# Loading the first four x tiles from ScalarE's DMA queue in a gated linear-attention layer

## What was changed

ScalarE issues the loads of x tiles 0 to 3 as the first four things of its program, into the same slots and with the same semaphores; SyncE skips them and issues from WQ piece 0 on, right behind the identity matrix. Slots, waits and all later loads stay.

```diff
@@ sp_program
         for n, e in enumerate(LOADS):
             i = n % NRING
+            if n < 4:
+                continue
             if n >= NRING:
                 old = LOADS[n - NRING]
@@ act_program
     def act_program(act):
+        for t in range(4):
+            act.dma_start(out=RING[t][:], in_=dx[t * 128:(t + 1) * 128, :]).then_inc(s_ring[t], 16)
         for st in STEPS:
```

## What the kernel has to compute

```python
xn = _layernorm(x)                                   # x: (8, 2048, 1024) f32
q, k, v = silu(xn @ Wq), silu(xn @ Wk), silu(xn @ Wv)     # 16 heads of 64
# linear attention in chunks of 128 tokens, a decaying state kv per head
o = (q k^T * mask) v + lam_q * (q kv);  kv = lam_c * kv + (k * lam_k)^T v
o = layernorm(o) * gamma + beta
s = (o * sigmoid(xn @ Wg1 @ Wg2)) @ Wo
g = silu(xn @ (W + up_aux @ lora_up @ lora_down @ down_aux)^T + b)
y = x + s * g
```

## The kernel as it stood

| | us |
|---|---|
| median of 3 runs | 436.02 (435.55 to 437.63) |
| profiled execution, its own time | 436.95 |
| its span (slowest core; the eight: 430.3 to 435.1) | 435.1 |
| PE busy / PEld busy | 373.1 (86%) / 284.9 (65%) |
| DVE / ACT / POOL busy | 167.7 / 181.7 / 161.7 |

### Its profile

How to read it: one execution, slowest core, us unless ns; L and a number is a source line. 1 busy time by engine, 2 the same in 40 slices (tenths; PEclk the granted TensorE clock), 3 DMA queues, 4 the chain that set the end, 5 groups by cost and what they waited for, 6 DMA issues and landing times.

```text
span 435.1 us, 10428 instructions; the slowest of 8 cores (430.3 to 435.1 us)
## 1 busy us (share of the span) xinstructions
PE 373.1 (86%) x3900; PEld 284.9 (65%) x3900; DVE 167.7 (39%) x239; ACT 181.7 (42%) x365; POOL 161.7 (37%) x188
## 2 busy tenths in 40 slices
PE   0496998646999999799979999799979999899883
PEld 0385844324778758685768768685768677776773
DVE  3500002974245526430646044612735052414622
ACT  0403026121562572627154543637262644535380
POOL 2648660357145135430360316130451226031624
PEclk9998999855999999999999999999989999999998
DMA  7999994447921422410152003310130002000112
GB/s 209 323 276 345 330 327 150 118 151 232 264 109 50 127 117 95 151 50 0 50 139 105 2 2 125 120 50 2 66 129 3 0 2 98 2 2 2 53 70 75
DMA packets 15985, 49.18 MB, mean 113 GB/s; under 512 B 1962, under 2 KB 4138, under 8 KB 15936
## 3 DMA queue, kind: packets, MB, share of 16 engines
q1 hardware_dynamic: 15936, 48.51, 34.9%
HBM read 40.11 MB, written 8.39 MB: 111 GB/s over the span
## 4 chain that ended last, share of the span: by engine, by line
PE 72%; ACT 7%; issue 6%; DVE 5%; DMA 5%; POOL 3%; SPq 1%; DVEq 0%; ACTq 0%; POOLq 0%
PE pr L717 43%; PE pr L727 6%; PE pr L604 5%; ACT ON L584 3%; DMA LDL<-ldownt 3%; DMA RING<-x 2%; PE ps L756 2%; PE po L784 2%; ACT UN L595 2%; PE pr L650 2%; PE pr L642 2%; PE pr L739 1%; PE pr L798 1%; PE po L772 1%; DVE YT L490 1%
## 5 line engine op out<-in xcount | busy, mean ns | idle before, releaser
L881 POOL TENSOR_TENSOR RING<-RING,SG 128x512 f32<-128x512 f32 x28 | 35.8, 1280 | 95.9 <-DVE SG L502 95.8
L467 DVE TENSOR_TENSOR SAB<-ps,MASKT 128x1024 bf16<-128x1024 f32 x32 | 39.1, 1223 | 75.7 <-PE ps L756 75.5
L717 PE MATMUL pr<-XNT,WF 128*128 128x256 bf16 x512 | 60.9, 280 | 5.6 <-DVE WF L457 5.6
L717 PEld LDWEIGHTS pr<-XNT,WF 128*128 128x128 bf16 x512 | 50.6, 100 | 14.3 <-issue 7.1
L595 ACT ACTIVATE UN<-pr,HALF 128x128 bf16<-128x128 bf16 x128 | 46.5, 471 | 18.5 <-PE pr L604 18.5
L717 PE MATMUL pr<-YT,WO 128*128 128x256 bf16 x448 | 53.1, 273 | 0.3 <-DVE YT L490 0.3
L490 DVE SCALAR_TENSOR_TENSOR YT<-TH,UN 128x1024 bf16<-128x1024 f32 x16 | 19.5, 1221 | 85.0 <-ACT UN L595 85.0
L717 PE MATMUL pr<-XNT,WQ 128*128 128x256 bf16 x384 | 48.1, 281 | 0.8 <-ACT XNT L521 0.8
L845 POOL TENSOR_SCALAR VEO<-MVO 128x1 f32<-128x1 f32 x16 | 5.2, 328 | 113.8 <-DVE MVO L421 113.8
L717 PEld LDWEIGHTS pr<-YT,WO 128*128 128x128 bf16 x448 | 42.1, 98 | 7.2 <-issue 1.7
L575 ACT ACTIVATE G<-pr,COLS 128x256 bf16<-128x256 f32 x64 | 26.9, 476 | 43.1 <-PE pr L717 43.1
(11 more groups left out here) (95 smaller groups left out, 515.1 us busy)
## 6 DMA issues: line engine op xcount, KB each, us to landing
RING<-x SPq DMA_DIRECT2D x16, 512.0 KB, 6.5
RING<-xt SPq DMA_DIRECT2D x16, 512.0 KB, 4.9
y<-RING SPq DMA_DIRECT2D x14, 512.0 KB, 2.7
RING<-wq SPq DMA_DIRECT2D x8, 512.0 KB, 11.0
RING<-wk SPq DMA_DIRECT2D x8, 512.0 KB, 14.8
RING<-wv SPq DMA_DIRECT2D x8, 512.0 KB, 14.1
RING<-wt SPq DMA_DIRECT2D x8, 512.0 KB, 10.8
RING<-wo SPq DMA_DIRECT2D x8, 512.0 KB, 5.0
```

The source lines that it names most:

```text
L467: dve.tensor_tensor(out=SAB[:, w * 1024:(w + 1) * 1024], in0=PS[:], in1=MASKT[:, w * 1024:(w + 1) * 1024], op=ALU.mult).then_inc(s_mk, 1)
L717: mm = pe.matmul(bank(st)[:, j * 256:(j + 1) * 256], WS[w][:, k * 1024 + oc * 128:k * 1024 + (oc + 1) * 128], src[:, k * 256:(k + 1) * 256 ...
L881: pool.tensor_tensor(out=acc, in0=acc, in1=SG[n % 2][:], op=ALU.add).then_inc(s_res, 1)
```

## Forecast, written ahead of the run

The prediction took the DMA-fed first 40 us to set the end, through the fourth tile's normalization and the small loads behind it, then mostly TensorE: 436.0 + 1.0 = 437.0 us, range 434.3 to 440.0.

## Timing with the edit

Slower: a run takes 0.92% more time than it did.

| | before | with the change |
|---|---|---|
| median | 436.53 us (6 runs) | 440.18 us (6 runs, 439.34 to 442.02) |
| ratio | 1 | 1.0092, 95% interval 1.0061 to 1.0122 |
| profiled execution, its own time | 436.95 us | 439.34 us |
| its span; slowest core; fastest core | 435.1 us; core 3; 430.3 | 437.8 us; core 0; 431.5 |

The kernel became slower by 0.9%, 3.65 us by the medians; forecast was 437.0 us, with a range to 440.0. One of the runs of before took 493.24 us, a disturbed one: the median of 436.53 counts it, the ratio does not, and without it the median is 436.02 us.

The account below looks back on a forecast made before the run.

Parts of the forecast that it names:

- early WQ pieces serve nobody: First 40 us: GpSimd casts no WQ piece before the four rstd; pieces issued about 1.9 us earlier only share engines with x.
- bytes and half shares: x loads: with half of the traffic, three tiles (3.15 MB) are in at 13.6 us, four (4.2 MB) at 16.5 us.
- The counter-case: Ramp, 1.5 to 10.5 us: at 350 GB/s over 0.5 MB more, loads about 1.5 us earlier, 434.5 us; no own chance.
- First step that failed: Fourth normalization: starts near 19.4 us instead of 17.97, about 1.4 us late.
- Second step that failed: Small loads behind WQ piece 7: land 0.7 to 1.4 us late; 1.0 us added to the total.
- a backlog that has become shorter by the same bytes: DMA queue ahead of the small loads: less left to move, so they land only 0.7 to 1.4 us late.
- a chain of TensorE alone: Behind TensorE's wait for the first WK cast: mostly TensorE work, so nothing gives the lateness back.
- Third step: TensorE before the first WK cast: its 3.7 us wait absorbs the Q projection's later start.

## Review

### Why the kernel became slower, and why the prediction missed

**The main cause.** With x on ScalarE's queue, SyncE's first four WQ pieces are issued at the same time, and the x tiles share the DMA engines with them. All loads go through a ring of eight slots: the x tiles take four, these WQ pieces the other four. The four tiles are needed first, and their ring slots are the ones into which WQ pieces 4 to 7 go. The fourth normalization started at 20.3 us instead of 17.3 (means of the cores), so the slots came free late; the other four slots held WQ pieces that GpSimd casts only after the rstd (the inverse standard deviation) of all four tiles. SyncE waited for a slot with nothing under way, then issued the small loads one by one into an empty queue, and the DMA engines ran dry: 232 GB/s from 18 to 27 us instead of 308, and 0.78 MB less moved by 60 us (means of the cores). At the 320 GB/s and more of that stage (322 on core 0 from 40 to 56 us) this is, as an estimate, 0.78 / 0.32 = 2.4 us for everything that is loaded behind it; ScalarE's first K result came 2.2 us late (52.65 instead of 50.42). Two runs show the two halves. Issuing x tiles and WQ pieces in turn from SyncE alone, without a second queue, took 439.80 us beside 436.30; and the kernel before, with the x tiles and the Q projection on time but WQ pieces 4 to 7 issued as late as with the change, took 439.41 beside 435.95, a ratio of 1.0089 against the change's 1.0092. Over all seven kernels measured the time goes with these bytes: the three that had moved 18.06 MB or more by 60 us took 435.4 to 436.6 us, the four with 17.78 MB or less 438.5 to 440.2.

**What held of the prediction.** It said that early WQ pieces serve nobody and take bandwidth from x, and that is the first half of the mechanism. It put the landing of the fourth tile at 16.5 us, from bytes and half shares; the statistics of it started at 16.9 us on the mean of the cores, right behind its landing. The Trainium skill, page "DMA: Bandwidth & Descriptors", section "Issuing engines are not separate DMA queues", says that transfers run on the same 16 engines and interleave, whoever issues them, and that a second issuer saves only issue time. The traces agree on the sharing: with the change the tiles landed 3 to 4 us apart, just as when one queue had x and WQ in turn. The counter-case, that two issuers would fill the ramp and win 1.5 us, did not come: by 10.5 us the cores had moved 2.17 MB on the mean instead of 2.06. (It had said that the ramp moved only 77 to 298 GB/s; one slice of that stretch has 355.)

**First step that failed: the time before.** The prediction took the fourth normalization to start at 17.97 us, a row of core 3, and to come 1.4 us later. Core 3 was one of two cores that waited for the third tile; on six cores no later tile was waited for beyond the second, and the mean was 17.26 us. And behind the fourth tile's landing the path to its normalization took 3.4 us (17.16 to 20.58 us), not the 2.9 us that I had put. With the fourth tile 0.4 us later than forecast, that makes 3.0 us (17.26 to 20.27), and not 1.4.

**Second step that failed, and the one that counts: the bytes that an empty queue doesn't move.** The prediction let the small loads follow 0.7 to 1.4 us late, "against a backlog that has become shorter by the same bytes", added 1.0 us for this and took the rest for a chain of TensorE alone. The first use of the small loads came 1.45 us late on the mean (32.21 to 33.66), just above the upper end of that. What stood at nothing in the sum is the time in which there is no backlog. With eight slots nothing can be issued until one is free, and the backlog went to zero: core 0's DMA engines were under a tenth busy for 1.35 us between 18 and 27 us, where before they were never under a half. The queue that ran dry did not make its bytes up, as the stage behind was bound by the transfers (the DMA engines of core 0 were 98% busy from 40 to 56 us): the first K result came 2.2 us late, and 0.78 MB were missing by 60 us. The forecast had +1.0 us for the whole; measured were +3.65 us by the medians.

**Third step: TensorE's wait as a cushion.** The prediction let the 3.7 us wait of TensorE for the first WK cast, a row of the slowest core, absorb the late Q projection. So it did. On the mean of the cores the first Q result came 2.8 us late (34.04 to 36.87), TensorE's idle time before the K projection fell from 2.0 to 0.7 us, and the K projection began 1.6 us late (37.45 to 39.01), about as much as the WK cast that ends the wait. But it was the wrong end to look at. With WQ pieces 4 to 7 issued late and the Q projection on time, the idle time grew to 4.3 us on the mean, 6.7 us on the slowest core, and the loss was as large. The wait was ended by loads, so it was no slack for them.

**The rivals that fell.** Neither the second queue nor ScalarE as issuer costs anything that was measured: with all eight first loads on ScalarE's queue in the old order the kernel took 435.40 us beside 436.30 (ratio 0.9985, 0.9963 to 1.0007), and with two queues but the first WQ piece held until x tile 1 had landed it took 436.64 (1.0016, 0.9992 to 1.0039).

**What stays open.** What the late small loads cost by themselves isn't shown. With the small loads issued one piece sooner in the change, and WQ piece 7 behind them, the kernel took 438.45 us beside 436.30 (1.0050, 1.0020 to 1.0081); they landed at 30.9 us, before their old time, but GpSimd then waited for WQ piece 7 and used them no sooner than 33.3 us.

Nor is all of the loss in a trace. The profiled pair differs by 2.4 us in time (439.34 and 436.95), which the estimate from the missing bytes covers; the medians differ by 3.65 us. The profiled execution with the change was the shortest of its six, the profiled one of before lies above its median. By the mean of the eight cores' spans the profiled pair differs by 1.9 us (432.5 and 434.4), all the executions on which the ratios of this document rest by 3.8 us (431.8 and 435.6). Where the executions without a trace lose the rest isn't shown.

### What to carry to other kernels

Here a second issuing queue took away the order of the loads: three of the four tiles that were needed first came later. Before loads are put side by side, ask which bytes are needed first and what their slots will be used for: where a slot of the first load is the next load's place, a late first load stops the issue, and the DMA engines can run dry some microseconds later, as they did here. Look for that hole in fine slices of the DMA row, and take a landing time from all cores rather than from the slowest one.

### What the runs showed of the hardware that was not expected

The first loads got going faster from ScalarE's queue than from SyncE's. In the slice from 3.0 to 4.5 us the mean of the eight cores was 309 GB/s with the change, 324 with all eight loads from ScalarE and 314 with WQ held, but 120 in the kernel before, 129 with one queue in turn and 118 with WQ 4 to 7 late, the three whose x tiles SyncE issues, behind the identity matrix. ScalarE's first issue was at 1.06 us and SyncE's first x issue at 1.50 us. The difference is 0.28 MB ((309 - 120) GB/s times 1.5 us); why it is so large for 0.44 us, no run shows. In the change it was of no use: the first x tile was taken up 0.6 us sooner on the mean (6.25 instead of 6.88 us), the second already 1.6 us later (10.23 instead of 8.65).

After its wait of 3.0 us TensorE slowed down a microsecond into the K projection. The chain of the kernel after, slowest core (start, duration, what):

```profile
41.01 0.60 PE pr L654 x4
...
42.04 0.81 PE pr L654 x4
42.85 0.85 PE po L654 x4
...
45.41 0.48 PE pr L654 x4
45.89 0.44 PE po L654 x4
```

Four such matmuls took 0.60 us at first (0.43 for the next four), then 0.85 and, from 45.9 us on, 0.44: the higher, the lower and again the higher of the clock's two levels (1.2 and 2.4 GHz); the granted clock of the stretch from 40 to 56 us was 0.89. The slowest core of the kernel before did the same behind its 3.7 us, with 0.91 there, so this is no part of the difference between these two cores.
